# Attention scores of a head pair on two 64-row tiles, with regrouped weight columns, fewer unit loads and reordered stages

**Profiler page.** One profiled execution on the slowest core, in us unless ns is written; L12 is line 12 of the kernel. 1 busy time (PEld: TensorE's weight loads), 2 busy tenths in 40 slices (PEclk: granted clock), 3 DMA queues, 4 the chain that ended last, 5 costly groups with the idle time before them and its releaser, 6 DMA issues.

```text
span 681.9 us, 14480 instructions
## 1 busy us (share of the span) xinstructions
PE 603.5 (89%) x4445; PEld 535.7 (79%) x4446; DVE 379.4 (56%) x824; ACT 258.3 (38%) x519; POOL 253.5 (37%) x204
## 2 busy tenths in 40 slices
PE   2999579999998565998999999999999999999993
PEld 1888356666666443898899999999999999999992
DVE  7674558888766565579998343333333333433331
ACT  1554055453546123544333333333333333333331
POOL 5564214445443443323323304234343433334321
PEclk9999779999999868999999999999999999999997
DMA  7798935799994733475645345774645483712211
GB/s 244 264 290 278 242 90 139 195 231 268 286 296 166 232 112 128 159 227 183 229 165 182 112 154 159 284 243 102 215 108 188 135 293 87 251 31 34 43 17 23
DMA packets 68776, 120.76 MB, mean 177 GB/s; under 512 B 8224, under 2 KB 43552, under 8 KB 68736
## 3 DMA queue, kind: packets, MB, share of 16 engines
q1 hardware_dynamic: 58464, 108.42, 49.7%
q0 software_dynamic: 7488, 10.23, 8.6%
q10 hardware_dynamic: 2784, 1.59, 0.9%
HBM read 73.80 MB, written 46.40 MB: 176 GB/s over the span
## 4 chain that ended last, share of the span: by engine, by line
PE 66%; DVE 17%; SPq 5%; issue 5%; ACT 2%; DMA 2%; ACTq 1%; POOL 0%; DVEq 0%; POOLq 0%
PE bank L1067 10%; PE bank L1068 9%; PE bank L1069 9%; PE bank L1095 5%; PE bank L1098 5%; PE bank L1079 5%; PE bank L1097 4%; PE bank L971 3%; DVE nmax L1333 3%; DVE rinv L1357 3%; PE bank L904 2%; PE bank L938 2%; PE bank L962 2%; PE bank L963 2%; SPq L391 2%
## 5 line engine op out<-in xcount | busy, mean ns | idle before, releaser
L1571 DVE TENSOR_TENSOR act<-sg,bank 128x384 f32<-128x384 f32 x110 | 57.2, 520 | 172.9 <-PE bank L1069 152.2
L579 POOL TENSOR_TENSOR hl<-raw,hl 128x768 fp32r<-128x768 f32 x42 | 77.1, 1836 | 135.3 <-ACT hl L739 135.3
L662 POOL DMA_INDIRECT out<-ye,toki x39 | 61.8, 1585 | 164.5 <-ACT ye L821 125.0
L800 ACT ACTIVATE sg<-bank 128x384 f32<-128x384 f32 x110 | 51.1, 464 | 170.5 <-PE bank L1069 170.5
L1067 PE MATMUL bank<-ring,xjh 128*128 x312 | 104.1, 334 | 3.3 <-issue 3.1
L1095 PE MATMUL bank<-ring,act_h 128*128 (+1 forms) x330 | 102.2, 310 | 5.2 <-DVE y_s L1596 3.9
L1069 PE MATMUL bank<-ring,xjh 128*128 x312 | 100.7, 323 | 0.0
L1068 PE MATMUL bank<-ring,xjl 128*128 x312 | 100.6, 322 | 0.0
L1098 PE MATMUL bank<-ring,act_l 128*128 (+1 forms) x330 | 90.5, 282 | 0.0
L807 ACT ACTIVATE act_h<-bank 128x384 fp32r<-128x384 f32 x110 | 54.1, 492 | 77.3 <-PE bank L1079 77.3
L1097 PE MATMUL bank<-ring,act_h 128*128 (+1 forms) x275 | 77.3, 281 | 0.0
(11 more groups left out here) (179 smaller groups left out, 1171.0 us busy)
## 6 DMA issues: line engine op xcount, KB each, us to landing
split_tab<-hl SPq DMA_DIRECT2D x28, 704.0 KB, 4.0
ring<-split_tab SPq DMA_DIRECT2D x28, 704.0 KB
raw<-L_ffn_exp_wgu SPq DMA_DIRECT2D x32, 352.0 KB, 4.6
q_st<-qk_tab SPq DMA_DIRECT2D x48, 128.0 KB, 3.7
k_st<-qk_tab SPq DMA_DIRECT2D x96, 64.0 KB, 3.7
split_tab<-hl SPq DMA_DIRECT2D x7, 768.0 KB, 4.4
ring<-split_tab SPq DMA_DIRECT2D x7, 768.0 KB
ring<-split_tab SPq DMA_DIRECT2D x7, 640.0 KB
```

The source lines that it names most:

```text
L579: pool.tensor_tensor(hl[r][:, 1, :], raw[r][:, :], hl[r][:, 0, :].bitcast(F32), ALU.subtract).then_inc(lo_rdy, 1)
L662: pool.indirect_dma_start(out[:, :], bass.IndirectOffsetOnAxis(toki[:, t:t + 1], 0), ye[t % DEEP][:, :], None, compute_op=ALU.add).then_in ...
```

**Timings so far.**

| | before |
|---|---|
| median of 3 runs (lowest to highest) | 686.25 us (684.91 to 687.5) |
| the profiled execution: time, span | 683.95 us, 681.9 us |
| busy over the span: PE, PEld, DVE, ACT, POOL | 89%, 79%, 56%, 38%, 37% |
| chain that ended last, by engine | PE 66%, DVE 17%, SPq 5%, issue 5%, ACT 2%, DMA 2% |

**Task.**

```python
x = x + xattn(layernorm(x), ctx)     # q from x; k, v from ctx; the 2048 tokens count as 2 sequences of 1024
x = x + ffn(layernorm(x))
# xattn: 16 heads of 16; heads 0-7 attend within segments of 256 tokens,
#        heads 8-15 within segments of 512 at every second token (256 tokens again)
scores = einsum('bnqhd,bnkhd->bnhqk', qi, ki) * d ** -0.5
o      = einsum('bnhqk,bnkhd->bnqhd', softmax(scores), vi)   # zero at tokens not selected
out    = (sigmoid(query @ Wg + bg) * o) @ Wo + bo
# ffn: a shared SwiGLU MLP (256 -> 704 -> 256) plus the top 2 of 8 expert MLPs of that size per token
```

**Modification.** It has seven parts. The columns of Wq and Wk (and their biases) are permuted on the host, so that a unit's rows in the table are one contiguous block per head of the pair. Head k of a pair occupies rows 64k to 64k+63 of q_st and k_st (high and low parts stacked), and its scores are products over those 64 rows, alternating between the two halves and two PSUM banks; the zeros of k_st and their memsets go. A unit is loaded by 8 DMAs instead of 12, and the load of unit 2 is issued after the last stores of queries and keys. The values and sums of unit u-1 are made within unit u, after two pairs, with 8 probability buffers instead of 6. ScalarE copies values and sums to SBUF, and VectorE divides from there, two units behind. The maxima's columns lie at other rows and pick is built from four pieces. The middle stage on VectorE is unrolled, in the order residual of s, low token part of s-2, norm of s-1.

```diff
@@ -54,7 +54,7 @@
 CHUNKS = SETS * NCH
 DEEP = 4
 ROWS = T + SEG
-QBUF, PBUF = 3, 6
+QBUF, PBUF = 3, 8
 BIG = 3.0e38
...
@@ -166,15 +166,16 @@
         sb = zone.sb
         v_pad = sb("v_pad", [P, UNITS * 2, GH, 2 * HDIM])
         q_st = [sb(f"q_st{b}", [P, PAIRS, SEG], F32R) for b in range(QBUF)]
-        k_st = [sb(f"k_st{b}", [P, PAIRS, 2 * SEG], F32R) for b in range(QBUF)]
-        nmax = [sb(f"nmax{h}", [P, 2, GH]) for h in range(2)]
+        k_st = [sb(f"k_st{b}", [P, PAIRS, SEG], F32R) for b in range(QBUF)]
+        nmax = [sb(f"nmax{h}", [P, 2, 2, PAIRS]) for h in range(2)]
         block1 = sb("block1", [P, 2, 2 * HDIM])
-        pT = [sb(f"pT{r}", [P, 2, 2, SEG]) for r in range(3)]
+        vsum = [sb(f"vsum{h}", [P, 2, SEG]) for h in range(2)]
+        pT = [sb(f"pT{r}", [P, 2, 2, SEG]) for r in range(PBUF - 3)]
         over = Zone(route.at, route.end)
         ctx2 = Zone(over.at, over.end).sb("ctx2", [P, NSEG - 2, 2 * D])
-        pT += [over.sb(f"pT{r}", [P, 2, 2, SEG]) for r in range(3, PBUF)]
+        pT += [over.sb(f"pT{r}", [P, 2, 2, SEG]) for r in range(PBUF - 3, PBUF)]
         over = Zone(front0, front0 + 4 * KD * D * 4)
-        pick = over.sb("pick", [P, GH, P], F32R)
+        pick = over.sb("pick", [P, PAIRS, P], F32R)
         mrow = [over.sb(f"mrow{h}", [P, SEG], F32R) for h in range(2)]
         mcol = over.sb("mcol", [P, 2, P], F32R)
         rinv = over.sb("rinv", [P, SEG])
...
@@ -379,17 +380,17 @@
                 sp.dma_start(qk_tab[ds(NSEG + i, 1), :, :, h * P:(h + 1) * P].rearrange("u j p t -> p (u j) t"),
                              qk_hl[h][:, :, SEG:SEG + P].bitcast(F32)).then_inc(qk_stored[h], 16)
-            def load_unit(u, halves):
+            def load_unit(u, heads):
                 b = u % QBUF
-                tab = qk_tab[u].rearrange("j (g r) t -> j r g t", g=PAIRS)
-                for c in range(2 * halves[0], 2 * halves[1]):
-                    rows = slice(2 * HDIM * c, 2 * HDIM * (c + 1))
-                    sp.dma_start(q_st[b][rows, :, :].bitcast(F32), tab[2 * (c // 2)]).then_inc(ld_unit[b], 16)
-                    for k in range(2):
-                        rows = slice(HDIM * (2 * c + k), HDIM * (2 * c + k + 1))
-                        sp.dma_start(k_st[b][rows, :, k * SEG:(k + 1) * SEG].bitcast(F32),
-                                     tab[1 + 2 * (c % 2)][k * HDIM:(k + 1) * HDIM]).then_inc(ld_unit[b], 16)
+                tab = qk_tab[u].rearrange("(v j) (k d g) t -> j k v d (g t)", v=2, k=2, g=PAIRS)
+                for k in range(*heads):
+                    for v in range(2):
+                        rows = slice(64 * k + 32 * v, 64 * k + 32 * (v + 1))
+                        for dst, src in ((q_st[b], tab[0, k, v:v + 1].to_broadcast([2, HDIM, PAIRS * SEG])),
+                                         (k_st[b], tab[1, k])):
+                            sp.dma_start(dst[rows, :, :].rearrange("p g t -> p (g t)").bitcast(F32), src)\
+                                .then_inc(ld_unit[b], 16)
             def load_raw(c):
...
@@ -463,15 +464,15 @@
                     store_qk(i - 1, h)
                     finish(2 * i + h - 2)
                 if i == 2:
-                    sp.wait_ge(pads_rdy, 1)
                     sp.wait_ge(qk_stored[0], at(qk_stored[0], 32))
                     load_unit(0, (0, 2))
-            for u in range(1, QBUF):
-                sp.wait_ge(qk_stored[u % 2], at(qk_stored[u % 2], 32 * (u // 2 + 1)))
-                load_unit(u, (0, 2))
+            sp.wait_ge(qk_stored[1], at(qk_stored[1], 32))
+            load_unit(1, (0, 2))
             for h in range(2):
                 store_qk(NSEG // 2 - 1, h)
+            sp.wait_ge(qk_stored[0], at(qk_stored[0], 64))
+            load_unit(2, (0, 2))
             for u in range(1, UNITS + 1):
                 for n in range(2):
                     if u - 1 + QBUF < UNITS:
...
@@ -581,9 +582,6 @@
             for h in range(2):
                 rsqrt1(h, h)
-            for b in range(QBUF):
-                step(pool.memset(k_st[b][:, :, :].bitcast(F32), 0.0))
-            pool.sem_inc(pads_rdy, 1)
             step(pool.memset(block1[:, :, :], 0.0))
             for k in range(2):
                 step(pool.memset(block1[:, k, k * HDIM:(k + 1) * HDIM], 1.0))
...
@@ -600,8 +598,11 @@
             for evacuated in (q_ev, k_ev, v_ev, ge_ev):
                 pool.wait_ge(evacuated, at(evacuated, NSEG))
             step(pool.memset(mcol[:, :, :].bitcast(F32), 0.0))
-            pool.tensor_tensor(pick[:, :, :], ident[:, 0:GH].unsqueeze(2).to_broadcast([P, GH, P]),
-                               ident[:, GH:2 * GH].unsqueeze(2).to_broadcast([P, GH, P]), ALU.add).then_inc(picks_rdy, 1)
+            one_of = [ident[:, r:r + PAIRS].unsqueeze(2).to_broadcast([P, PAIRS, P]) for r in (0, PAIRS, 64, 64 + PAIRS)]
+            step(pool.tensor_tensor(pick[:, :, :], one_of[0], one_of[1], ALU.add))
+            for rows in one_of[2:]:
+                step(pool.tensor_tensor(pick[:, :, :], pick[:, :, :].bitcast(F32), rows, ALU.add))
+            pool.sem_inc(picks_rdy, 1)
             def add_bias(s):
...
@@ -751,12 +752,19 @@
             def exps(u, hp):
                 g = 4 * u + hp
-                for kb in range(2):
-                    n = 2 * g + kb
+                for k in range(2):
+                    n = 2 * g + k
                     sc.wait_ge(st_ps, n + 1)
-                    if kb == 0 and g >= PBUF:
+                    if k == 0 and g >= PBUF:
                         sc.wait_ge(pv_ps, (g - PBUF) // PAIRS + 1)
-                    sc.activation(pT[g % PBUF][:, kb, :, :], view(bank[n % 4], 2, SEG), ACT.Exp).then_inc(p_rdy, 1)
+                    sc.activation(pT[g % PBUF][:, k, :, :], view(bank[n % 4], 2, SEG), ACT.Exp).then_inc(p_rdy, 1)
+
+            def take_values(u):
+
+                sc.wait_ge(pv_ps, u + 1)
+                if u >= 2:
+                    sc.wait_ge(o_ev, u - 1)
+                sc.activation(vsum[u % 2][:, :, :], view(bank[4], 2, SEG), ACT.Copy).then_inc(vsum_rdy, 1)
             for h in range(2):
                 sc.wait_ge(qk_stored[h], at(qk_stored[h], 32 * (NSEG // 2)))
...
@@ -769,8 +777,11 @@
                     split_high(FRONT_CHUNKS + 2 * u - 1, 1, (FRONT_CHUNKS + 2 * u - 1) // 2)
                 exps(u, 2)
                 exps(u, 3)
+                if u:
+                    take_values(u - 1)
                 split_high(FRONT_CHUNKS + 2 * u, 0, (FRONT_CHUNKS + 2 * u) // 2)
             split_high(MID0 - 1, 1, (MID0 - 1) // 2)
+            take_values(UNITS - 1)
             def tokens2(s, h):
...
@@ -930,13 +941,16 @@
             def scores(u, hp):
                 if hp == 0:
-                    pe.wait_ge(ld_unit[u % QBUF], 16 * 12 * (u // QBUF + 1))
+                    pe.wait_ge(ld_unit[u % QBUF], 16 * 8 * (u // QBUF + 1))
                 for qb in range(2):
-                    n = 8 * u + 2 * hp + qb
-                    if n >= 2:
-                        pe.wait_ge(m_rdy, n - 1)
-                    pe.matmul(bank[6 + qb][:, :], q_st[u % QBUF][:, hp, qb * P:(qb + 1) * P],
-                              k_st[u % QBUF][:, hp, :], start=True, stop=True).then_inc(s_ps, 1)
+                    for k in range(2):
+                        n, rows = 8 * u + 2 * hp + k, slice(64 * k, 64 * (k + 1))
+                        if qb == 0 and n >= 2:
+                            pe.wait_ge(m_rdy, n - 1)
+                        last = pe.matmul(bank[6 + k][:, qb * SEG:(qb + 1) * SEG], q_st[u % QBUF][rows, hp, qb * P:(qb + 1) * P],
+                                         k_st[u % QBUF][rows, hp, :], start=True, stop=True)
+                        if qb == 1:
+                            last.then_inc(s_ps, 1)
             def turn_maxima(u):
...
@@ -953,15 +967,19 @@
                     pe.wait_ge(mrow_rdy, u + 1)
                     pe.wait_ge(picks_rdy, 1)
                 for kb in range(2):
-                    n = 8 * u + 2 * hp + kb
-                    if n >= 4:
-                        pe.wait_ge(p_rdy, n - 3)
-                    for k in range(2):
-                        o = bank[n % 4][:, k * SEG:(k + 1) * SEG]
-                        keys = slice(k * SEG + kb * P, k * SEG + (kb + 1) * P)
-                        pe.matmul(o, k_st[u % QBUF][:, hp, keys], q_st[u % QBUF][:, hp, :], start=True, stop=False)
-                        last = pe.matmul(o, pick[:, 2 * hp + k, :], mrow[u % 2][:, :], start=False, stop=True)
-                    last.then_inc(st_ps, 1)
+                    for maxima in range(2):
+                        for k in range(2):
+                            n, rows = 8 * u + 2 * hp + k, slice(64 * k, 64 * (k + 1))
+                            o = bank[n % 4][:, kb * SEG:(kb + 1) * SEG]
+                            if kb == 0 and not maxima and n >= 4:
+                                pe.wait_ge(p_rdy, n - 3)
+                            if maxima:
```

(76 more changed lines are left out.)

**Predicted.** The prediction took SyncE's issuing to bound the front, VectorE to bind attention after the change, and VectorE's waits to set the middle; gains of 8 + 9 + 8 = 25 us gave 662 us, range 647 to 679.

**Outcome.** The kernel now needs 21.1% more time.

| | before | after |
|---|---|---|
| median (lowest to highest), us | 686.34 (684.91 to 687.5) | 830.98 (830.41 to 831.91) |
| ratio to before, 95% interval | | 1.211 (1.2084 to 1.2136) |
| span of the profiled execution | 681.9 us | 829.0 us |
| front: start to the first exponential | 88.2 | 109.9 |
| attention: to the first output projection | 138.9 | 266.9 |

The change made the kernel 21% slower. Of the 147 us of span, attention took 128 and the front 22; the middle gained 3 us and the MLP kept its time.

The account below looks back on a forecast made before the run.

Parts of the forecast that it names:

- what a load costs: Front: 20 loads fewer at 0.47 us of SyncE's issuing each, 9.4 us less, counted as 8 us.
- DMA "near full": Attention: DMA was taken as already near full; with gaps and this, a unit was put at 10.6 us.
- The named way to a slower kernel: Attention: TensorE granted half its clock, 7 us become 14 us a unit, 31 us more, about 701 us; slower 0.10.
- Front: Start to first exponential: less SyncE issuing ahead of the last stores of queries and keys, 8 us less.
- Row tiles: Attention, TensorE: two row tiles side by side halve the products of scores and transposed scores, 2.9 us less a unit.
- Attention's bound: Attention: VectorE binds at 10.0 us a unit, 10.6 us with gaps; 11 units x 0.8 give 9 us less.
- The middle's term: Middle: with VectorE's new order a pair of segments takes 8.8 us instead of 10.8 us, 8 us less over four.

**Why the prediction was wrong.**

The forecast was 662 us (range 647 to 679), 25 us less than the 686.25 us known then, with a chance of 0.10 for a slower kernel. By its own sum it is 661.

**The main cause.** The changed kernel takes 830.98 us instead of 686.34 because each of its unit loads runs on only two of the 16 DMA engines. Each load brings 32 rows of 4 KB, and its source is walked as 2 x 16: two copies of the query rows, or high and low part of the key rows, outermost. With the 16 outermost and the 2 inside, and nothing else altered, the kernel took 666.12 us, 3.0% less than before (ratio 0.9698, 0.9668 to 0.9729); with an outermost step of 4 it took 715.99 us, and with the queries alone on all engines 737.15 us. The time of attention follows the bytes that fall on the busiest engine if a load uses as many engines as its outermost step: 644 KB a unit gave 267 us, 420 gave 188, 388 gave 168.5, which is 0.41 to 0.45 us per KB. At 196 KB (131 us, 0.67 per KB) they no longer set it alone. In the trace of the changed kernel exactly two packets were in flight for 73% of the time from 130 to 190 us and never fewer, with a step of 4 exactly four for 42% and never fewer.

The Trainium skill has this in "DMA: Bandwidth & Descriptors", section "Rules for kernel authors": an outermost dimension of fewer than 16, "e.g. a leading zero-stride broadcast of c copies", confines the whole transfer to at most that many engines. The runs with 2, 4 and 16 agree by their times and by the packets in flight; the kept traces do not number the engine of a packet. The same page of the Trainium skill, section "Specifications", gives about 27 GiB/s for one engine; that is 29.0 GB/s. Here 64 KB on each of two engines in 2.30 us is 28.5 GB/s, which agrees.

**The step that failed: what a load costs.** The prediction counted 20 loads fewer at 0.47 us of issue each, and took it that a load of 128 KB would come as those of before did (q_st loads of the same size landed in 3.7 us, median). In the changed kernel a load occupied the queue for 2.3 us when another was ahead of it, and one landed after 18.2 us. The cost was not the issue but the transfer, which the prediction put at nothing for the new form of the loads. By what the trace then showed, 1 MB on two engines is 8 x 2.3 = 18.4 us, against a unit of 11.4 us.

**DMA "near full" was read as an average.** The prediction noted that the DMA share in attention was near 1 before, and allowed a little for it. In the changed kernel the share was 0.27 from 130 to 230 us while TensorE waited for loads. The share is a mean over 16 engines: two full engines are 0.125 of it.

**The named way to a slower kernel was the wrong one.** It was TensorE at half its clock throughout attention, at about 701 us. The granted clock did fall, to 0.67 and 0.76 from 130 to 150 and from 150 to 170 us, where TensorE was busy for only half of the time and idle for the rest, mostly waiting for loads. But with the loads spread over 16 engines and the same products, it was 1.00 and 0.91 in these stretches. The lower clock went with the wait and did not cause it.

**Most of the gains that were forecast are there, once the loads are spread.** 25 us were predicted, and 17.4 us of span were found (681.9 to 664.5). The 666.12 us of that kernel lie in the forecast's range, but it is another kernel than the one that was forecast. Stage by stage:

| stage | before | loads on 16 engines | gain | predicted |
|---|---|---|---|---|
| front, to the first exponential | 88.2 | 81.4 | 6.8 | 8 |
| attention | 138.9 | 130.7 | 8.2 | 9 |
| middle | 42.4 | 39.7 | 2.7 | 8 |
| MLP | 412.4 | 412.7 | -0.3 | 0 |

*Front.* The forecast was that 20 loads fewer, at 0.47 us of issue each, let the last stores of queries and keys go sooner. They do; a load now takes 0.59 us to issue, not 0.47.

*Row tiles.* The forecast was that two 64-row products run side by side, and they do. The timeline of TensorE (start, length, line, operation, tiles, count) in the kernel before, and then in the kernel with spread loads:

```profile
173.01 0.28 PE L962 MATMUL bank<-q_st,k_st 128*128 128x256 f32 x1
173.13 0.28 PE L963 MATMUL bank<-mrow,pick 128*128 128x256 f32 x1
```

```profile
94.91 0.28 PE L979 MATMUL bank<-q_st,k_st 64*128 64x256 f32 x2
95.03 0.28 PE L977 MATMUL bank<-mrow,pick 64*128 64x256 f32 x2
95.15 0.28 PE L979 MATMUL bank<-q_st,k_st 64*128 64x256 f32 x2
95.27 0.28 PE L977 MATMUL bank<-mrow,pick 64*128 64x256 f32 x2
```

A pair begins every 0.12 us, where one 128-row product began every 0.12 before: by this the transposed scores of a unit, 32 products, fall from 3.8 to 1.9 us.

*Attention's bound was another.* VectorE was to bind at 10.0 us of work a unit, for 10.6 us with gaps. With spread loads it was busy for 43.65 of the 60 us from 130 to 190, which is 7.9 us a unit, while the DMA share there was 0.97 at 292 GB/s:

```profile
130.00:190.00 60.00, 47.06 (x622) 30.88 (x626) 43.65 (x72) 35.10 (x61) 29.59 (x21) 0.97 0.97 292
```

A unit took 130.7 / 12 = 10.9 us. The size was about right, the reason was not, so this part is luck: in these 60 us VectorE was not the bound, and full DMA engines are the likely one. TensorE waited only 12.0 us for loads in the whole kernel, and no run varies the DMA load alone from here, so that is argued and not shown.

*The middle's term was mis-sized.* It was 8 us, from a steady step of 8.8 us for two segments instead of 10.8. The step was forecast well: from 220.12 to 228.67 us two segments took 8.55. Over the eight residuals (first to last) 34.3 us became 27.7, a gain of 6.6. But the new order puts the low part of segment 6 ahead of the norm of segment 7, so that the end drains in a row, as the chain of waits of the kernel with spread loads shows:

```profile
220.12 0.61 DVE x_all L1416
...
228.67 0.61 DVE x_all L1416
...
242.84 0.61 DVE x_all L1416
...
247.37 1.13 PE bank L896 x4
248.52 0.61 ACT x2h L789
...
249.87 0.74 DVE xn L1282 x2
250.65 1.12 PE bank L896 x4
251.76 0.43 PE bank L1058
```

From the last residual to the last logits it is 251.76 - 242.84 = 8.9 us, against 5.0 before, 3.9 us given back. The chain before, last residual and last logits:

```profile
264.48 0.69 DVE x_all L1392
...
269.50 0.43 PE bank L1036
```

**What to carry to other kernels.**

When a load is merged into fewer and longer rows, look at the first step of its source's pattern: here copies or parts belonged inside, and a step of 16 outside. The sign in a profile is an engine that waits long for the loaded tile, beside a DMA share far below 1 (154.7 us at 0.27). Issues of microseconds in the queue are a further sign, but can be missing: with only the key loads left on a step of 2, they were issued in 0.62 us, and TensorE still waited 68.4 us for them. A new order that hides a wait in the steady state should be followed to its last two steps, where the same order can put the wait back.

**What the runs showed that was not expected.**

Loads on two engines hold up more than their own data: the four weight loads of 352 KB that were issued between 66 and 136 us in the changed kernel landed after 14.6 us (median), after 3.7 before and after 3.6 with the unit loads on 16 engines, and a store of queries and keys held the queue for 7.54 us behind the loads.

VectorE's two small operations on the maxima's columns took 1077 and 856 ns on average before, and 175 and 303 ns with spread loads, for the same 128 x 16 elements in another layout:

```profile
L1368 DVE TENSOR_TENSOR mcol<-nmax,mcol 128x16 fp32r<-128x16 f32 x11 | 3.3, 303 | 0.4
...
L1367 DVE CAST mcol<-nmax 128x16 fp32r<-128x16 f32 x11 | 1.9, 175 | 0.4
```

That is 1.45 us a unit, and part of why VectorE was no longer the bound. The layout is not the reason, for the layout before gives both times. From the kernel before, with the operation of GpSimd that ran beside the first of them (start, length):

```profile
118.08 1.83 POOL L562 TENSOR_TENSOR ring<-raw,ring 128x768 fp32r<-128x768 f32 x1 [2.35 <-ACT ring L729]
...
118.22 1.72 DVE L1343 CAST mcol<-nmax 128x16 fp32r<-128x16 f32 x1
...
188.30 0.17 DVE L1343 CAST mcol<-nmax 128x16 fp32r<-128x16 f32 x1
```

Of the 24 such operations before, 15 began while an operation of GpSimd was running, and each of them ended within 0.04 us after that one had ended; the other 9 took 0.17 to 0.18 us. With spread loads one of 24 met GpSimd and took 1.57 us, and the others took 0.17 to 0.18. So these two operations waited for GpSimd, and the 1.45 us came from GpSimd's work falling at other times, which the forecast had not counted on.
